# Inverse norms of q and k: a guard and a power on GpSimd in place of ten VectorE operations

**Profile.** One profiled execution on the slowest core, in us unless ns is written; L12 is line 12 of the kernel. 1 busy time (PEld: TensorE's weight loads), 2 busy tenths in 40 slices (PEclk: granted clock), 3 DMA queues, 4 the chain that ended last, 5 costly groups with the idle time before them and its releaser, 6 DMA issues.

```text
span 361.7 us, 7639 instructions; the slowest of 8 cores (357.8 to 361.7 us)
## 1 busy us (share of the span) xinstructions
PE 297.5 (82%) x2774; PEld 190.2 (53%) x2774; DVE 290.3 (80%) x834; ACT 181.3 (50%) x408; POOL 127.3 (35%) x112
## 2 busy tenths in 40 slices
PE   0999959679897888978989889889788897897952
PEld 0455533347664456744567454666445674456742
DVE  0486546999779997699986999977999779998744
ACT  0357732464643764536755348463375453665410
POOL 9180002565014652056430265502464215643000
PEclk9988996999999999999999999999999999999975
DMA  6995000035400465001662006530046000322000
GB/s 158 344 333 199 1 0 0 2 87 126 169 2 1 116 190 197 0 0 49 191 161 101 2 11 198 134 159 0 0 112 196 20 2 2 88 66 53 2 7 7
DMA packets 10692, 31.52 MB, mean 87 GB/s; under 512 B 2080, under 2 KB 2848, under 8 KB 9120
## 3 DMA queue, kind: packets, MB, share of 16 engines
q1 hardware_dynamic: 10656, 31.04, 28.7%
HBM read 19.89 MB, written 0.13 MB: 55 GB/s over the span
## 4 chain that ended last, share of the span: by engine, by line
DVE 51%; PE 31%; ACT 8%; issue 7%; DMA 2%; SPq 0%; DVEq 0%; ACTq 0%
DVE arena L839 7%; DVE n L847 6%; DVE arena L841 6%; DVE nm L873 3%; DVE rn L788 3%; PE psC L563 3%; DVE guess L862 3%; PE psT L500 3%; DVE guess L866 2%; ACT L694 2%; PE psC L578 2%; DVE nm_high L878 2%; PE psA L483 2%; DVE sums L888 2%; DMA arena<-qkw_dram 2%
## 5 line engine op out<-in xcount | busy, mean ns | idle before, releaser
L379 POOL TENSOR_TENSOR arena<-arena 128x512 f32<-128x512 f32 x48 | 60.9, 1268 | 140.1 <-DVE arena L841 140.0
L384 POOL TENSOR_TENSOR arena<-arena,rn 128x512 f32<-128x512 f32 x48 | 49.0, 1042 | 55.2 <-DVE rn L868 55.2
L500 PE MATMUL psT<-ident,arena 128*128 128x128 f32 x288 | 45.2, 280 | 15.3 <-POOL arena L384 11.0
L500 PEld LDWEIGHTS psT<-ident,arena 128*128 128x128 f32 x288 | 32.2, 141 | 32.9 <-POOL arena L384 18.3
L847 DVE TENSOR_REDUCE n<-arena 128x8 f32<-128x512 f32 x48 | 32.5, 678 | 6.9 <-ACT arena L668 6.9
L685 ACT COPY kT<-psT 64x512 f32<-64x512 f32 x48 | 27.9, 581 | 6.6 <-PE psT L500 6.1
L483 PE MATMUL psA<-wqkv,XS 128*128 128x512 f32 x48 | 27.5, 656 | 1.7 <-issue 1.0
L668 ACT ACTIVATE arena<-psB 128x512 f32<-128x512 f32 x24 | 14.4, 598 | 28.9 <-DVE n L847 27.8
L668 ACT ACTIVATE arena<-psA 128x512 f32<-128x512 f32 x24 | 14.3, 597 | 25.1 <-PE psA L483 25.0
L491 PE MATMUL psC<-wqkv,XS 128*128 128x512 f32 x48 | 25.8, 621 | 0.8 <-ACT arena L662 0.8
L677 ACT COPY arena<-psT 128x512 f32<-128x512 f32 x24 | 14.0, 585 | 24.2 <-PE psT L500 24.2
(11 more groups left out here) (118 smaller groups left out, 646.3 us busy)
## 6 DMA issues: line engine op xcount, KB each, us to landing
wqkv<-wqkv_dram SPq DMA_DIRECT2D x6, 1536.0 KB, 8.2
Vw<-arena SPq DMA_DIRECT2D x72, 128.0 KB, 2.4
rest<-rest_dram SPq DMA_DIRECT2D x6, 1045.0 KB, 6.7
Vw<-arena SPq DMA_DIRECT2D x24, 64.0 KB, 2.1
arena<-qkw_dram SPq DMA_DIRECT2D x1, 768.0 KB, 9.1
scales<-scales_dram SPq DMA_DIRECT2D x1, 768.0 KB, 10.1
arena<-vw_dram SPq DMA_DIRECT2D x1, 512.0 KB, 7.8
arena<-vb_dram SPq DMA_DIRECT2D x1, 512.0 KB, 10.1
```

What stands on the lines that cost most here:

```text
L379: nc.gpsimd.tensor_tensor(qs[t][j], qs[t][j], qc[t][j % 2], ALU.add).then_inc(added[t], 1)
L384: nc.gpsimd.tensor_tensor(heads(qs[t][j]), heads(qs[t][j]), rn[t][:, HALF_HEADS * j:HALF_HEADS * j + HALF_HEADS].unsqueeze(2) .to_broadcas ...
L500: mm = nc.tensor.transpose(bank[:, 128 * c:128 * c + 128], source[:, 128 * c:128 * c + 128], ident[:, :])
```

**Starting point.**

| quantity | value |
|---|---|
| time, median of 3 runs | 362.73 us (361.53 to 363.63) |
| span of the profiled execution, slowest core | 361.7 us (the cores: 357.8 to 361.7) |
| TensorE matmul busy | 297.5 us, 82% |
| VectorE busy | 290.3 us, 80%, 834 instructions |
| ScalarE busy | 181.3 us, 50% |
| GpSimd busy | 127.3 us, 35%, 112 instructions |
| GpSimd addition, 128x512 (L379), mean | 1268 ns, x48 |
| GpSimd scaling by the inverse norm, 128x512 (L384), mean | 1042 ns, x48 |

**Task.**

```python
def l2norm(t):
    return t / jnp.maximum(jnp.linalg.norm(t, axis=-1, keepdims=True), 1e-12)

def attn_layer(x, Wqkv, qs, ksc, Wo):
    q, k, v = jnp.split(x @ Wqkv, 3, -1)        # 16 heads of 64
    q = l2norm(q) * qs
    k = l2norm(k) * ksc
    q = q * cos * scale + rotate_half(q) * sin * scale
    k = k * cos * inv + rotate_half(k) * sin * inv
    out = local_attention(q, k, v)              # windows of 32, each looks one window back
    return out @ Wo
```

**Change tried.** The ten operations `norm_step` and their beats are gone from VectorE. GpSimd gets `inverse_norm`: a maximum with 1e-24 and then a power with an array of -0.5 as the exponent, once for each layer, tile and half. The constant factor of the cubic steps is no longer divided out of the rotary table. The order of all other operations is as before; `sum_squares` gets a wait that keeps it from overwriting norms that are still to be read.

```diff
-CUBIC = 2
-NORM_OPS = 2 + 4 * CUBIC
-NORM_MULTIPLE = (8 / 3) ** CUBIC
-NORM_STEPS = ((21, 24, 28, 30, 32, 34, 38, 44, 45, 47), (61, 65, 68, 70, 72, 73, 74, 76, 77, 78)), ((37, 39, 41, 45, 50, 55, 58, 60, 64, 66), (71, 77, 86, 91, 92, 94, 95, 97, 99, 100))
 ADD = (12, 22, 56, 67), (28, 35, 47, 84)
+INVERSE_NORM = (13, 57), (29, 68)
 SCALE_QK = (49, 52, 81, 85), (69, 73, 101, 104)
...
-    rotary = np.stack([cos * scale * QK_SCALE, sin * scale * QK_SCALE, cos / scale, sin / scale], 1) / NORM_MULTIPLE
+    rotary = np.stack([cos * scale * QK_SCALE, sin * scale * QK_SCALE, cos / scale, sin / scale], 1) 
...
+            nc.gpsimd.memset(minus_half[:, :], -0.5).then_inc(cleared, 1)
+
+            pool.wait_ge(cleared, 2)
...
+            def inverse_norm(l, t, h):
+
+                at = slice(HEADS * h, HEADS * h + HEADS)
+                pool.wait_ge(summed[t], 4 * l + 2 * h + 2)
+                nc.gpsimd.tensor_scalar(n2[t][:, at], n2[t][:, at], 1e-24, None, ALU.max).then_inc(guarded[t], 1)
+                pool.wait_ge(guarded[t], 2 * l + h + 1)
+                nc.gpsimd.tensor_tensor(rn[t][:, at], n2[t][:, at], minus_half[:, :], ALU.pow).then_inc(normed[t], 1)
+
             def scale_qk(l, t, j):
                 pool.wait_ge(added[t], 4 * l + j + 1)
-                pool.wait_ge(norm_ops[t], NORM_OPS * (2 * l + j // 2 + 1))
+                pool.wait_ge(normed[t], 2 * l + j // 2 + 1)
...
             def beat(l, t, s):
                 if s in ADD[t]:
                     add(l, t, ADD[t].index(s))
+                if s in INVERSE_NORM[t]:
+                    inverse_norm(l, t, INVERSE_NORM[t].index(s))
...
             def sum_squares(l, t, j):
 
                 dve.wait_ge(squared[t], 4 * l + j + 1)
+                need(dve, normed[t], 2 * l + j // 2 - 1)
                 nc.vector.tensor_reduce(n2[t][:, HALF_HEADS * j:HALF_HEADS * j + HALF_HEADS], heads(sq[t]), AX.X, ALU.add).then_inc(summed[t], 1)
-
-            def norm_step(l, t, h, i):
...
-                for h in range(2):
-                    if s in NORM_STEPS[t][h]:
-                        norm_step(l, t, h, NORM_STEPS[t][h].index(s))
```

More of the change, by code:

```diff
@@ L245, in both @@
             return [sb(f"{name}{t}", shape) for t in range(TILES)]
-        n2, rn, guess = both("n2", [PARTS, 2 * HEADS]), both("rn", [PARTS, 2 * HEADS]), both("guess", [PARTS, HEADS])
-        product = both("product", [PARTS, HEADS])
+        n2, rn = both("n2", [PARTS, 2 * HEADS]), both("rn", [PARTS, 2 * HEADS])
+        minus_half = sb("minus_half", [PARTS, HEADS])
         nm_high, nm_low = ([sb(f"{name}{t}", [PARTS, HEADS], BF16) for t in range(TILES)] for name in ("nm_high", "nm_low"))
@@ L276, in postln_kernel @@
         scored, maxed, high_done, low_done, shifted, exped, sums_done, pv_done, recip_done, ctx_ready = (sems(n) for n in ("scored", "maxed", "high_done", "low_done", "shifted", "exped", "sums_done", "pv_done", "recip_done", "ctx_ready"))
-        norm_ops = sems("norm_ops")
+        guarded, normed = sems("guarded"), sems("normed")
         wo_done, ln_in, centred, csq_done, dev_ops, xn_done, xn_turned, xg_done = (
```

**Forecast.** The prediction took VectorE's ordered work as the bound, TensorE next. Some 3 us less a layer gives 18 to 20 us over six layers, with GpSimd's added work fitting its idle time: 343 us, range 332 to 358.

**After the run.** Change in run time: +5.9%.

The kernel became slower: 384.57 us median against 362.46 us, a ratio of 1.059 (95% interval 1.056 to 1.062). The prediction was 343 us with a range of 332 to 358; the time lies outside it, and above the kernel before. In some runs the cores of one die show a lower granted clock and the time is longer (here one of four, 403.1 us); they count in the medians and not in the ratios.

The account below looks back on a forecast made before the run.

Parts of the forecast that it names:

- VectorE sets the pace: Between 155 and 200 us, about one layer, VectorE's ordered work sets the pace, busy for 39.73 us of 45.
- TensorE is the next limit: In the same stretch TensorE stands close behind VectorE, busy for 38.76 us of 45.
- The size of a layer: One feed-forward layer of both tiles was taken as about 45 us, expected to shrink to 42.
- VectorE would lose 11.8 us a layer and need about 28: Taking 240 operations off VectorE saves 11.8 us of its busy time a layer, leaving about 28 us.
- The sum of 70.6 us: Busy time of the 240 operations taken off VectorE over the whole kernel, added from six groups: 70.6 us.
- the scalar-tensor-tensor forms take 172 ns: Among VectorE's removed operations these forms average 172 ns, against 396 to 508 for tensor-tensor and tensor-scalar forms.
- the relief would shorten a layer by some 3 us: With less VectorE work a layer goes from about 45 us to 42, 3 us above TensorE's own work.
- the 18 to 20 forecast: Gain over six layers from taking the operations off VectorE: 18 to 20 us.
- a power takes 1 to 2 us: Each of GpSimd's 24 new powers was guessed at 1 to 2 us, as no row had one.
- four powers fit into GpSimd's 28 idle us: Four powers a layer make 4 to 8 us on GpSimd, which fits into its 28 idle us.
- the scaling could start earlier: Ten chained operations become two, so GpSimd's scaling can start earlier; no size given.
- The way to the other side: A slow 8 us power makes GpSimd need 49 us a layer and bound the kernel, near 390 us; slower at 0.12.

**Why the prediction was wrong.**

**The main cause.** One of the four powers a layer stands in GpSimd's strict order ahead of two scalings that TensorE waits for and that don't need it. It holds them for 2.93 us, TensorE stands still for 3.56 us, and then works at half clock (0.50) for 5.8 us. With only this power made a product of 0.22 us, which leaves half of that tile's inverse norms out, and the three others kept, the kernel took 353.4 us in place of 384.6. With the guard and the power moved behind the two scalings, and all work kept, it took 348.3 us. So it takes both, the length of the power and its place. The kernel before took 362.5 to 363.3 us in the same comparisons.

**That VectorE sets the pace** was right: its relief is worth 15 us where no stall hides it (below). That TensorE is the next limit is not shown; in the fastest kernel it is busy for 40.30 us of a layer of 45.14. The size of a layer was off: the prediction took a stretch of 45 us for a layer, and it is 47.94 us, with VectorE busy for 42.60 and TensorE for 41.70.

**That VectorE would lose 11.8 us a layer and need about 28** was too much: it lost 7.36 us, from 42.60 to 35.24. The sum of 70.6 us adds up durations, and in the trace neighbouring operations of VectorE overlap: the groups of the kernel before add up to 326 us for 290.3 us of busy time. And part came back: the two small operations on nm_high and nm_low rose from 385 to 523 ns and from 166 to 421 ns on average, 9.5 us in all. The prediction also read that the scalar-tensor-tensor forms take 172 ns; one of the three took 250.

**That the relief would shorten a layer by some 3 us** was right in size, but hidden. With the second guard and power of tile 1 behind the two scalings the layer takes 45.14 us, 2.80 less than before. The kernel before, with its ten steps and the same load of guards and powers added in that place, took 363.4 us, with the steps gone 348.3 us: the relief is worth 15 us, against the 18 to 20 forecast; the first layer gained nothing (45.13 us, and 44.87 before), so six times 3 us was too many. In the place that the change chose, the same pair is 386.3 and 384.6 us, so that 1.7 us are left, no more than the noise.

**That a power takes 1 to 2 us**, a guess, was too low: 2.93 us. This alone did not turn the result: with the right order 24 such powers and their guards cost 0.25% beside the full work of VectorE. What a power of 1 to 2 us would have cost in the place chosen was not measured.

**That four powers fit into GpSimd's 28 idle us** is the step that failed. The sum does fit: 30.5 us of a layer of 51.2. But the prediction compared a sum with a sum, and never looked at what stands behind each power in GpSimd's order. The beats of tile 1 say it: guard and power at 68, the scalings at 69 and 73, TensorE's turn of q at 75. The guard also waits for the sum of squares of beat 67, and so 1.30 us of waiting came in ahead of the same scalings.

**That the scaling could start earlier**, since ten chained operations became two, was right for tile 0: its first scalings start 5.7 us behind the layer's first addition, against 7.0 us in the kernel before. It was wrong for the first half of tile 1, with 26.9 us against 24.6. Its norms were ready early, but its scalings waited for the norms of the second half.

**The clock was not in the prediction's sum.** Transposes of the identity in the stall, which hasten nothing that the path needs, brought the time from 384.6 to 374.3 us, so at least 10 us of the loss are work at 1.2 GHz.

**The way to the other side** was named as a slow power of 8 us that fills GpSimd. The sign was that of the power, but the mechanism was not: GpSimd was busy for 52% of the span, and a power of 2.9 us in one place was enough. That its 390 us lies near the measured 384.6 us is luck.

One result looks odd: with all four powers made products the kernel took 353.8 us, and not less than with one. There GpSimd's long operations fall on three chained VectorE steps, which take 1.07, 0.96 and 0.96 us in place of 0.22, 0.16 and 0.22; TensorE then waits 2.22 us for the normalised x, with half clock behind it. What stays open is how much of the time this costs, as no run tested it.

**What to carry to other kernels.**

When work moves to an engine with idle time, compare more than sums. For each new operation, look up what stands right behind it in that engine's order and who waits for it; a long operation belongs behind the work that others wait for, if its own reader comes later. Here moving one pair of operations by six beats turned a loss of 6% into a gain of 4%. Count a new stall of TensorE together with the half clock that may follow it: here 2.71 us of operation cost 5.28 us of layer. A gain on one engine can only be judged once no new wait hides it: the same relief was worth 1.7 us beside the stall and 15 us without it. What an engine gets back is not the sum of the durations taken off it: that was 11.8 us a layer here, and VectorE's busy time fell by 7.36.

**What the hardware showed that was not expected.**

The power on GpSimd is dear, and its cost grows with the elements. Three single powers, made at the start of one run, with their durations (shortest, median, longest) and first and last start:

```profile
L378 POOL TENSOR_TENSOR root<-base x3: 1767/3402/5408, 26.9 to 31.9; 128x8 f32<-128x8 f32 x1, 128x16 f32<-128x16 f32 x1, 128x32 f32<-128x32 f32 x1
```

They were issued in the order 8, 16 and 32 elements a partition, so these took 1.77, 3.40 and 5.41 us on constants of 2; the 16 elements of the kernel, with an exponent of -0.5, took 2.93 us in every case, and a product of the same shape 0.22 us.

Some small VectorE operations wait for the end of GpSimd's long one. VectorE's timeline in the changed kernel:

```profile
182.29 1.08 DVE L866 CAST nm_high<-nm 128x8 bf16<-128x8 f32 x1
183.41 1.18 DVE L871 TENSOR_TENSOR nm_low<-nm,nm_high 128x8 bf16<-128x8 f32 x1
```

Their medians are 0.31 and 0.17 us; here they end at 183.37 and 184.59 us, within 0.03 us of the ends of GpSimd's two additions (182.08 to 184.57 us in all). The Trainium skill, "GPSIMD Engine Reference", section "Specifications", says that GpSimd's interfaces to SBUF are shared with VectorE, with contention for VectorE instructions in a two-port mode or with two SBUF inputs; this trace agrees for the subtraction, which has two inputs in SBUF (1.18 us against 0.17), and the cast shows the same delay. The scalar-tensor-tensor steps of one element ahead of the normalised x show it as well (0.96 to 1.08 us against 0.16 and 0.22), in the run with products in place of all powers, where each ends with an addition or a scaling of GpSimd. A power did not hold them: beside one, in the changed kernel, they took 0.22 and 0.16 us.

The steps that the change removed look like the same thing. In the kernel before, the first operation of a cubic step took 0.16 us at the shortest, 0.18 in the median and 1.27 at the longest. And in the run of 363.4 us, which keeps all ten steps and adds guards and powers on GpSimd, the averages shifted: the guess by bits went from 508 to 291 ns, the last operation of a cubic step from 173 to 306. No run took GpSimd away from beside them.
